# Mixture-of-experts layer of a flamingo block: a deeper order of the units, and the last attention values in three parts

## The edit

TensorE makes first halves for three units before the loop and then stays three units ahead, and spreads the first block's weights two units ahead. VectorE weights unit p + 1 before it makes the low part of unit p, and multiplies the halves of unit p + 2 after it, with a wait that the low part of the slot's last unit is done. ScalarE rounds the high part of unit p ahead of SiLU of unit p + 2. In the last attention block the weighted values go over two quarters, then one, then one; the one in the middle comes after the transposes of the last quarter.

```diff
@@ -869,6 +869,8 @@
             def glu_unit(p):
                 kind, b, q = UNITS0[p]
                 v.wait_ge(silu0, p + 1)
+                if p >= 3:
+                    v.wait_ge(glu_lo_done, p - 2)
                 v.scalar_tensor_tensor(out=glu[:, p % 3, :], in0=bank(3 + p % 3),
                                        scalar=col("be3", q) if kind == "expert" else col("bs3"), in1=silu[:, p % 3, :],
                                        op0=ALU.add, op1=ALU.mult).then_inc(glu0, 1)
@@ -990,14 +992,16 @@
             glu_unit(6)
             comb_low(0, minus_low0, P)
 
+            weighted_unit(B)
             for p in range(B, len(UNITS0)):
                 _, b, q = UNITS0[p]
-                weighted_unit(p)
-                if p > B + 1 and p + 1 < len(UNITS0):
-                    glu_unit(p + 1)
+                if p + 1 < len(UNITS0):
+                    weighted_unit(p + 1)
                 if b and q == 0:
                     block_done(b - 1)
                 glu_low(p)
+                if p > B and p + 2 < len(UNITS0):
+                    glu_unit(p + 2)
             block_done(B - 1)
 
             def last_block_added(w):
@@ -1499,14 +1503,15 @@
             silu_unit(B + 1)
             shared_part(B - 1)
             silu_unit(B + 2)
+            silu_unit(B + 3)
             comb_high(0, P)
             comb_whole()
             glu_high(B)
             glu_high(B + 1)
             for p in range(B + 2, len(UNITS0)):
-                if p + 1 < len(UNITS0):
-                    silu_unit(p + 1)
                 glu_high(p)
+                if p + 2 < len(UNITS0):
+                    silu_unit(p + 2)
                 if 1 <= p - B - 2 < B:
                     block_weights(p - B - 2)
 
@@ -1758,10 +1763,12 @@
             def attention(b, last):
                 for j in range(4):
                     if j == 3:
-                        weighted_values(b, 0, 3)
+                        weighted_values(b, 0, 2 if last else 3)
                     transpose_weights(4 * b + j, j)
                     if not (last and j > 0):
                         scores(4 * b + j + 3, b if j < 1 else b + 1, j + 3)
+                if last:
+                    weighted_values(b, 2, 3)
                 weighted_values(b, 3, 4).then_inc(pv_done, 1)
 
             pe.wait_ge(t_evac, 4 * T_LAT + 4)
@@ -1833,11 +1840,11 @@
 
             pe.wait_ge(w0_lo, len(SPLIT0))
             pe.wait_ge(t_evac, 4 * T_E0 + 4)
-            up_unit0(0)
-            up_unit0(1)
+            for p in range(3):
+                up_unit0(p)
             for p in range(len(UNITS0)):
-                if p + 2 < len(UNITS0):
-                    up_unit0(p + 2)
+                if p + 3 < len(UNITS0):
+                    up_unit0(p + 3)
                 if p == B:
                     pe.wait_ge(shared_out, B)
                     warm(4, 6)
@@ -1848,8 +1855,9 @@
                     spread0(p)
                     pe.wait_ge(comb_full, 1)
                     warm(6, 6)
-                if p >= B and experts(p + 1) < E0 // 2:
                     spread0(p + 1)
+                if p >= B and experts(p + 2) < E0 // 2:
+                    spread0(p + 2)
                 down_unit0(p)
             pe.wait_ge(silu0, 9 * B)
             t_set(T_X2, T2, lambda w: pe.wait_ge(acc0, 1 + w // 4))
```

## What the kernel has to compute

```python
h1 = jnp.einsum('td,edi->tei', xf, We1) + be1
h3 = jnp.einsum('td,edi->tei', xf, We3) + be3
h = jax.nn.silu(h1) * h3
yo = jnp.einsum('tei,eid->ted', h, We2) + be2
y = jnp.einsum('te,ted->td', combine, yo)
z = jax.nn.silu(xf @ ws1 + bs1) * (xf @ ws3 + bs3) @ ws2 + bs2
return (y + z).reshape(shape)
```

## Where the time went without the edit

| what | before |
|---|---|
| median of 3 runs | 572.01 us |
| the profiled execution: its time, its span | 570.5 us, 568.8 us |
| mean granted TensorE clock | 0.944 |
| TensorE matmul, VectorE, ScalarE busy in the span | 489.2, 429.0, 350.3 us |
| 200 to 215 us (a block of the expert layer), 15 us: PE, DVE, ACT busy | 14.73, 12.95, 8.11 us |
| granted clock from 200 to 215 us | 1.00 |
| in 174 to 251 us: PEld waited for glu_lo, L889 | 11.6 us, 26 times |
| in 174 to 251 us: ACT waited at SiLU, L1474, for PE | 26.6 us, 28 times |
| in 174 to 251 us: DVE waited at L872 for SiLU | 6.2 us, 14 times |

### Its profile

How to read it: one execution, slowest core, us unless ns; L and a number is a source line. 1 busy time by engine, 2 the same in 40 slices (tenths; PEclk the granted TensorE clock), 3 DMA queues, 4 the chain that set the end, 5 groups by cost and what they waited for, 6 DMA issues and landing times.

```text
span 568.8 us, 8675 instructions
## 1 busy us (share of the span) xinstructions
PE 489.2 (86%) x2723; PEld 381.7 (67%) x2723; DVE 429.0 (75%) x1111; ACT 350.3 (62%) x627; POOL 94.2 (17%) x152
## 2 busy tenths in 40 slices
PE   4987799998988999979928208988999999999996
PEld 4646687876856777745914108776888888888885
DVE  2676997973897988877578987597787767677676
ACT  1667554554564655533467101278899999999994
POOL 8057823405480000000000000040000000000000
PEclk8899999999899999999859757999999999999999
DMA  8500000026002033300000000002200111111002
GB/s 250 113 2 1 0 1 0 0 97 199 1 2 92 22 120 111 109 11 2 28 21 1 1 1 0 1 2 75 83 0 20 37 57 45 48 53 39 1 0 75
DMA packets 18820, 24.48 MB, mean 43 GB/s; under 512 B 6508, under 2 KB 9376, under 8 KB 18528
## 3 DMA queue, kind: packets, MB, share of 16 engines
q1 hardware_dynamic: 17327, 21.09, 12.4%
q10 hardware_dynamic: 1456, 2.95, 1.5%
HBM read 21.93 MB, written 1.44 MB: 41 GB/s over the span
## 4 chain that ended last, share of the span: by engine, by line
PE 63%; DVE 24%; ACT 5%; issue 3%; POOL 2%; DMA 2%; ACTq 2%; DVEq 0%
PE PS L1717 14%; PE PS L1721 13%; PE PS L1718 13%; PE PS L1754 6%; PE PS L1629 5%; PE PS L1743 2%; POOL A_lo L594 2%; DVE R L1160 2%; ACTq L1546 2%; PE PS L1680 2%; DVE glu_lo L889 2%; DVE R L1040 2%; DMA cn<-in_ctx 2%; DVE A L872 1%; ACT A L1474 1%
## 5 line engine op out<-in xcount | busy, mean ns | idle before, releaser
L1214 DVE TENSOR_TENSOR gelu_lo<-R,gelu_hi 128x512 fp32r<-128x512 f32 x128 | 88.6, 693 | 45.3 <-ACT gelu_hi L1584 41.7
L1578 ACT ACTIVATE R<-PS,b1c 128x512 f32<-128x512 f32 x128 | 88.2, 689 | 8.2 <-PE PS L1721 3.1
L1584 ACT ACTIVATE gelu_hi<-R 128x512 fp32r<-128x512 f32 x128 | 81.0, 633 | 4.1
L1629 PE MATMUL PS<-ident 128*128 128x128 f32 x288 | 37.7, 295 | 28.6 <-DVE R L1160 27.1
L1629 PEld LDWEIGHTS PS<-ident 128*128 128x128 f32 x288 | 36.8, 210 | 30.2 <-DVE R L1160 27.7
L1717 PE MATMUL PS<-gelu_hi,fc_lo 128*128 128x512 f32 x128 | 51.5, 402 | 2.8 <-DVE gelu_lo L1214 2.7
L1717 PE MATMUL PS<-x_hi,fc_lo 128*128 128x512 f32 (+1 forms) x128 | 51.0, 398 | 0.1
L1721 PE MATMUL PS<-x_hi,fc_hi 128*128 128x512 f32 (+1 forms) x128 | 50.4, 393 | 0.4 <-DVE T L1231 0.4
L1721 PE MATMUL PS<-gelu_hi,fc_hi 128*128 128x512 f32 x128 | 50.4, 393 | 0.0
L1718 PE MATMUL PS<-gelu_lo,fc_hi 128*128 128x512 f32 x128 | 50.2, 392 | 0.0
L1718 PE MATMUL PS<-x_lo,fc_hi 128*128 128x512 f32 (+1 forms) x128 | 49.9, 390 | 0.0
(11 more groups left out here) (379 smaller groups left out, 1114.5 us busy)
## 6 DMA issues: line engine op xcount, KB each, us to landing
Y<-comb_rows SPq DMA_DIRECT2D x48, 128.0 KB, 2.8
we<-comb_rows SPq DMA_DIRECT2D x18, 256.0 KB, 3.2
R<-in_L_ffn_fc_w SPq DMA_DIRECT2D x1, 2048.0 KB, 9.2
we<-in_L_ffn_We SPq DMA_DIRECT2D x3, 512.0 KB, 7.6
sel_words<-comb_rows SPq DMA_DIRECT2D x6, 256.0 KB, 3.2
X<-in_x ACTq DMA_DIRECT2D x1, 1024.0 KB, 5.7
R<-in_L_xattn_Wkv ACTq DMA_DIRECT2D x1, 1024.0 KB, 8.2
out<-X SPq DMA_DIRECT2D x4, 256.0 KB, 2.6
```

Of the source, the lines that this page charges most:

```text
L1214: v.tensor_tensor(gelu_lo[:, u % 4, :], gelu[:, u % 4, :], gelu_hi[:, u % 4, :].bitcast(F32), ALU.subtract).then_inc(gelu_lo_done, 1)
L1578: s.activation(gelu[:, u % 4, :], bank(u % 4), ACT.Gelu_apprx_tanh, bias=b1c[:, u:u + 1]).then_inc(gelu1, 1)
L1584: s.activation(gelu_hi[:, u % 4, :], gelu[:, u % 4, :], ACT.Copy).then_inc(gelu_hi_done, 1)
L1629: pe.matmul(bank(k, P), ident[:, :], ident[:, :], start=True, stop=True)
```

## Measured

The edit saved 1.1% of the run time.

The changed kernel takes 565.79 us, the median of 5 runs (565.4 to 570.47), beside 572.01 us before (5 runs, 570.38 to 575.24). The ratio is 0.9894, with a 95% interval of 0.9852 to 0.9937. The profiled execution took 565.55 us, with a span of 563.7 us (568.8 us before). Executions of one kernel differ: 19 further runs of the kernel before took 570.0 to 577.5 us at mean granted clocks from 0.944 down to 0.927, so whole times are compared as ratios with intervals, and stages in one profiled execution of each kernel.

What follows compares the result with a forecast made beforehand. In the expert layer TensorE was taken as the bound, waiting every second unit for the low part; 5.9 - 1.2 + 1.3, about 6 us saved, gave 566.0 us, range 563.4 to 569.0 us.

Steps and rivals of the forecast that it cites:

- the ring: Expert layer: TensorE's wait comes round first halves, SiLU, product, weighting, high part, low part; the change makes it a unit longer.
- 5.9 us from waits that end: Expert layer: TensorE should run nearly without waits for the low part, saving 32 units times 0.185 us.
- 1.2 us lost: Expert layer: first unit's low part stands behind the second weighting, and two almost full engines collide at block ends; 1.2 us.
- 1.3 us in the attention: Last attention block: copy waits of 0.93 and 0.84 us avoided or covered, three parts taking 9.6 instead of 9.2 us.
- The step on the order: Expert layer: the change removes no arithmetic and makes the ring a unit longer in time; 2.255 us a unit before.
- About 2.05 us a unit: Expert layer: VectorE's pace with the weighting straight behind its product, just below TensorE's 2.07 us.
- The way to a slower kernel: Expert layer: VectorE overlaps nothing and binds at 2.3 us a unit, about 574 us; chance 0.06 of over 1% slower.
- 125 and 230 ns were reckoned: Last attention block, weighted values: a matmul over 128 columns takes 125 ns, one over 256 columns an estimated 230 ns.

## Looking back

### Why the prediction was right, and where its sum was not

**The main cause is the expert layer, and in it TensorE's first halves three units ahead of the second products.** With the expert layer's part of the change alone the kernel took 0.9880 of the time before (0.9799 to 0.9961); the whole change takes 0.9894 (0.9852 to 0.9937). In the kernel before, a second product that had to wait started a ring: its matmuls, the next first halves, SiLU, product, low part, and again a second product that had to wait. (The forecast had the weighting and the high part in the ring too; in the rows the low part stood only behind the next unit's product, 0.67 us after its start.) The ring took 4.51 us and carried two units, so 2.255 us a unit, where TensorE's own work is 2.07 us. With a lead of three the same ring would carry three units, 1.5 us a unit, so TensorE's own work binds: 2.08 us a unit was measured, without a gap. The lead alone (TensorE three units ahead, every order as before) brought the second and third block of the layer from 18.75 and 18.74 us to 17.05 and 17.11 us, all that the whole change gains there (17.10 us each). This is shown on the layer, which fell from 78.70 to 74.10 us, and not on the whole time: with the lead alone the kernel took 0.9965 of the time before, and its interval, 0.9928 to 1.0001, doesn't exclude that nothing changed.

**Forecast and time agree.** The forecast was 566.0 us, with 563.4 to 569.0 us as the range; measured was 565.79 us. The sum behind it, 5.9 us from waits that end, less 1.2 us lost, plus 1.3 us in the attention, has the right mechanism in the main and the right total, but its terms are off in opposite directions, so that the closeness to 0.2 us is partly luck. In the profiled executions the changed kernel was 0.28 us ahead already at the attention's last block, won 2.16 us there, lost 1.31 us at the first routing, won 6.75 us in the expert layer, and lost 0.22 us and then, at the second routing, 2.58 us: 5.1 us of span.

**The step on the order was too simple.** The forecast took lead and order together as one change that makes the ring a unit longer. They are not alike. The new order with TensorE still two units ahead made the kernel slower: 586.43 us, 1.0217 times before (1.0133 to 1.0302). It puts the weighting between product and low part, and the ring became 5.25 us for two units, 2.6 us each. Three units ahead the same ring would need 1.75 us a unit and hides behind 2.08 us. So the order can pay only once the lead is there.

**The 1.2 us of losses were mis-sized: the layer gained 6.75 us, not 4.7 us.** From the transposed routing weights to the last block's sum it took 78.70 us before and 71.95 us after. The first block did gain less than its share (0.67 us, where eight units times 0.185 us are 1.5 us). But no unit lost at a block's end: the second and third block gained 1.65 us each. And the last block gained 2.79 us, which the forecast had not seen. There TensorE has no first halves of a next block to make, and VectorE and ScalarE set the end. With the lead alone this block took 17.11 us, through a ring of weighting, high part and low part of 2.00 us a unit; with the new order as well it took 15.21 us, at 1.99 us a unit. So the 1.90 us come from the end and not from the pace. By the rows, about 1.2 us are the order's: each weighting is done a unit ahead, so that the last two low parts run straight behind each other. The other 0.7 us are the clock's: with the lead alone it fell to 0.50 at the last matmuls (244 to 246 us), and the sum waited 1.81 us for them instead of 1.12 us. Why it fell there wasn't tried. The 2.15 us that the new order adds to the lead in the layer (74.10 to 71.95 us) thus hold 0.7 us that aren't shown to be its own.

**VectorE stayed below TensorE, as forecast.** About 2.05 us a unit were forecast for the new order, and 1.99 us measured. The way to a slower kernel, a VectorE that overlaps nothing and needs 2.3 us a unit, did not come: only the product that the weighting reads lost its overlap (0.78 us to the next start instead of 0.67 us). The Trainium skill, page "VectorE: DVE Perf Modes", section "The DRAIN you can't avoid", says of eight copies, with a semaphore after each or only after the last, that "the semaphore costs nothing extra here". Here a pair whose second operation waits for the first was 0.11 us slower from start to start than a pair whose second waits for something done before.

**The attention's 1.3 us do not show as a gain of the whole kernel.** Locally they were more: 2.16 us of the chain (2.44 us ahead, of which 0.28 us were there already), since the two single quarters ran back to back at 116 ns a matmul and the 256 columns took 225 ns, where 125 and 230 ns were reckoned. But with this part alone the kernel took 0.9998 of the time before; the interval (0.9954 to 1.0043) leaves room for 1.3 us, and shows no gain. In its profiled execution it was 2.54 us ahead at the attention's end and 1.55 us late after the second layer's routing. What lies between are two falls of the granted clock to 0.50, which is the lower of its levels, 1.2 GHz: 32 logit matmuls took 4.86 us instead of 3.53 us, and 16 of the second layer 3.21 us instead of 1.70 us. The changed kernel shows both (4.83 and 3.21 us); in the four profiled kernels without this part the same matmuls took 3.49 to 3.77 us, and 1.70 to 1.99 us. In these executions the two falls cost more than the shorter chain gave, and the expert layer's extra 2 us made up for it. That the shorter attention brings the falls isn't shown. It rests on one profiled execution of each of the six kernels. The second fall comes, shorter, in two kernels without this part as well: 0.50 from 371 to 373 us with the lead alone, and 0.56 from 372 to 374 us with the whole expert layer's part. And over all executions the mean granted clock reached 0.943 or more in six of 19 of the kernel before, but in none of ten with the attention's part alone and in none of ten with the lead alone. Why the clock falls earlier in some executions stays open.

### What to carry to other kernels

Where in-order engines pass tiles round a ring, divide the ring's time by the number of units that are on their way (here 4.51 us by two), and compare that with the busiest engine's own time (here 2.07 us): if it is larger, give the engine that starts the ring one unit more of lead before changing any order behind it. An order that puts more work between a result and the one that waits for it lengthens the ring and is paid by the lead; tried without the lead it can look like a mistake (here 586.43 us, beside 573.62 us before), and at the end of the loop, where the first engine has run out of work, it can be what counts. Before a saving is added to a sum, look at the granted clock of what follows it: here 2.54 us ahead at the attention's end were 1.55 us late behind the second layer's routing.

### What was not expected of the hardware

The granted clock fell to 0.50 while TensorE's busy time had no gap: 2.00 us of matmul in each window of 2 us from 146 to 156 us, with 1.00 in the first of them and 0.50 in the middle. What the engine did before it fell was 128-column transposes and warming matmuls of the normalization and then logit matmuls of 16 columns; the clock came back (1.00 from 156 us on) when first halves of 512 columns had run for some us at the lower level. The second fall, from 367 us, came behind the same mix, with logits of 8 columns, and lasted through 512-column products until about 378 us. The Trainium skill, page "TensorE: Matmul & The Clock Gate", Part 1, says that "the default state is throttled, and activity releases the throttle", and gives idleness as what brings the throttle back. Ahead of this first fall the profile has almost none: TensorE was busy 7.97 of the 8 us from 140 to 148 us. With the lead alone the clock fell at 244 us behind idle time (TensorE busy 2.02 of the 4 us ahead), and in the kernel before it stayed at 1.00 behind more of it (1.63 of the 4 us from 246 to 250 us). So the busy time that a profile shows is not enough to tell whether the clock will hold.
